# A two-layer graph kernel on eight cores: ScalarE requests the adjacency rows in its own DMA queue, and three phases take their degrees later

## The chip, the cores and the metric

The kernel runs on the 8 cores of one Trainium2 chip. Each core computes 512 of the 4096 output rows and all cores run the same program on rotated inputs. No data passes between cores. The metric is the device time of the slowest core in microseconds (us).

## What is computed

The reference is two graph layers over a dense 4096 x 4096 adjacency matrix in float32, 256 features wide. Cut to what matters:

```python
deg  = adj.sum(axis=1)                              # layer 0
dinv = (deg + 1.0) ** -0.5
aug  = dinv[:, None] * (adj + eye) * dinv[None, :]
x    = layernorm(x + relu(aug @ x @ w0))
# layer 1: two gated aggregations, one of them an attention over the edges
h    = x @ W_sa
e    = where(adj != 0, exp(-leaky_relu(h @ a_left + (h @ a_right).T)), 0)
x_a  = (e / (e.sum(axis=1, keepdims=True) + 1e-5)) @ h
x_b  = adj @ (x @ W_gcnb) + b_gcnb
x    = layernorm(x + sigmoid(gate_a * x_a + gate_b * x_b))
```

Each core needs the result of layer 0 for all 4096 nodes, so each reads the whole adjacency matrix once for the products; `dinv` needs row sums before a node may be used.

## The kernel before

**Products.** Float32 operands are split in two float32r parts, high and low: ScalarE copies a block to `part_hi` (`high`, L1032), VectorE subtracts (`part_lo`, `low`, L725), and TensorE (PE) makes three products of them with the stationary `sta_hi` and `sta_lo` (L569). A **unit** is one piece of work that passes all three engines in the same order. An `L` unit of phases 0 to 5 is 2 node tiles of 128 by 512 target columns: 12 matmuls of 128x512 for each of two column halves. Y units multiply transposed x with the first weight (L646).

**Phases.** Layer 0 adds over source nodes in seven phases: tiles 0 to 4, 4 to 8, 8 to 12, 12 to 16, 16 to 20, 20 to 24, and 24 to 32. Units have numbers over the whole program; phase 0 starts at unit 2, phases 1 to 5 at units 18, 35, 52, 69 and 86, the last at 104. A phase can start only when `dinv` of its tiles is known and the tiles are scaled: `roots` on GpSimd (POOL, L1172) gives `dinv`, `stationary_high` on ScalarE (L1041) gives `sta_hi`, `stationary_low` on VectorE (L770, four instructions in a phase) gives `sta_lo`.

**Degrees.** The sum of a row has two sources. Its part from the phase's first column on comes from row pieces, 64 in all, of 128 rows by 1024 (12 of them 512) columns: they are loaded to four places `pieces` and summed by ScalarE with an accumulating copy (`row_sum`, L1017), 16 of them in phase 0 and 12 in phase 1. The rest comes out of the blocks that pass anyway: POOL adds them into `deg_left` (`left_sum`, L1163, two instructions a unit), and PE folds that with a few one-column matmuls (`left_degrees`). VectorE's `degrees(k + 1)` (L759, L762) joins both. `AHEADS` says how many units before the end of phase k this is due; it also sets where `roots` and the `sta` steps stand (`STA_HIGH`, `STA_LOW`) and up to which unit the row pieces are spread over the phase (`phase_steps`).

**Buffers.** The blocks go round through six places `raw`. SyncE requests a block for a place once `low`, and where there is one `left_sum`, of the unit that held it are done. At the start 16 blocks are loaded for the first degrees (`START_SUMS`); ten of them stay in SBUF, six of these in the places that transposed x takes later. Where tiles of `raw` hold the diagonal, POOL adds the identity before `high` may read (`diagonal`, L1150).

**Who requests what.** All transfers are requested by SyncE, in one order of steps: in phase 0 it is block, row piece, block, row piece, and so on. Before the n-th row piece it waits until ScalarE has summed piece n - 4 (`row_done`). Transposed x is requested at the seventh unit of each phase (`XT_AT`), after a wait for the blocks that stayed in its place.

Of the kernel before, what the change touches and what calls it, by code (L numbers as in the profile page):

```python
# [30 lines left out]
P = 128  # L31
# [9 lines left out]
LAST = len(PHASES) - 1  # L41
# [3 lines left out]
PIECE, PIECES = 1024, 4  # L45
# [48 lines left out]
XT_LOADS = [(0, 4, -1), (4, 8, -1), (8, 12, 1), (12, 16, 2), (16, 20, 3), (20, 24, 4), (24, 32, 5)]  # L94
XT_AT = 6
SETUP = 4
# [4 lines left out]

AHEADS = [3, 4, 5, 5, 5, 5]
STA_HIGH = {3: (1, 1), 4: (2, 1), 5: (3, 2)}
STA_LOW = {3: (1, 1, 1, 1), 4: (2, 1, 1, 1), 5: (3, 2, 1, 1)}

# [159 lines left out]
def two_layers(nc, x, xt, rows, blocks, own, w0, w_sa, w_sat, a_cols, w_gc, b_gc, w_sum, w_self, b_ab, eye, out):  # L265
    with ExitStack() as ctx:
# [163 lines left out]
        def _(sp):  # L430
            def load_row(r):
                st, _, c0, c1 = r
                n = ROW_INDEX[r]
                if n >= PIECES:
                    sp.wait_ge(row_done, n - PIECES + 1)
                sp.dma_start(pieces[:, n % PIECES, 0:c1 - c0], rows[st * P:(st + 1) * P, c0:c1]).then_inc(row_in[n % PIECES], 16)

            def load_xt(k):
                for b, (a, z, after) in enumerate(XT_LOADS):
                    if after == k:  # L440
                        if z > TILES - 4:
                            sp.wait_ge(rows_ready, 1)
                        if k > 0:
                            sp.wait_ge(lo_ready, max(u.n for u in UNITS if u.kind == "L" and u.stays and u.k <= min(k, 3)) + 1)
                        sp.dma_start(nodes[:, a:z, :], xt[:, a:z, :]).then_inc(xt_in[b], 16)
# [38 lines left out]
            for k in range(LAST + 1):  # L484
                for n, (what, step) in enumerate(phase_steps(k)):
                    if what == "unit" and step.n == START[k] + XT_AT:
                        load_xt(k)
                    if what == "row":
                        load_row(step)
                    elif step.kind in "LA" and not step.stays and not (k == 0 and step.i == 0):  # L490
                        load_block(step)
# [518 lines left out]
        @block.scalar  # L1010
        def _(act):
            def row_sum(r):
                st, w, c0, c1 = r
                n = ROW_INDEX[r]
                act.wait_ge(row_in[n % PIECES], 16 * (n // PIECES + 1))
                piece = pieces[:, n % PIECES, 0:c1 - c0]
                act.activation(piece, piece, ACT.Copy, accum_out=deg_parts[:, st, w:w + 1]).then_inc(row_done, 1)  # L1017
# [73 lines left out]
            for u in UNITS[:START[0] + 2]:  # L1091
                high(u)
            stationary_high(0, 0)
            stationary_high(0, 1)

            def keep_chunk_row(k):
# [3 lines left out]
            for k in range(LAST):  # L1100
                for what, step in phase_steps(k):
                    if what == "row":
                        row_sum(step)
                    else:
                        if step.n > START[0] + 1:
                            high(step)
                        if UNITS[step.n - 2].kind == "L" and UNITS[step.n - 2].row_summed and UNITS[step.n - 2].ends:
                            keep_chunk_row(k)
                        if step.n >= START[k] + 2 and UNITS[step.n - 2].kind == "Y":
                            keep_y(UNITS[step.n - 2].b)  # L1110
# [33 lines left out]
        def _(pool):  # L1144
# [55 lines left out]
            for k in range(LAST):  # L1200
                for u in UNITS[START[k]:START[k + 1]]:
                    for soon in UNITS[u.n + 1:u.n + 2]:
                        if soon.diagonal and 0 < soon.n - START[0] - 1 and soon.k < LAST:
                            diagonal(soon)
                            pool.drain()
# [68 lines left out]
```

## Time and profile before

| | us |
|---|---|
| median of 3 runs | 574.82 |
| lowest and highest | 573.85, 590.57 |
| profiled execution, slowest core's program | 574.63 |
| its span (core 7) | 572.8 |
| spans of the eight cores | 562.4 to 572.8 |

| engine, core 7 | busy us | share of the span |
|---|---|---|
| PE | 520.2 | 91% |
| VectorE (DVE) | 434.7 | 76% |
| ScalarE (ACT) | 312.4 | 55% |
| POOL | 251.3 | 44% |

The span is the time from the first to the last instruction of a core; the profiled execution's own time lies 1.8 us above it. A busy share is an average over stages; the digits of the 40 slices show PE at 90% or more from about 215 us on, but for a few slices of the last phase, and lower in several slices before. The DMA engines are at 90% or more in 12 of the 40 slices, 7 of these among the first 10.

### The profile page before, as it was taken

The page shows a single profiled execution, that of the slowest core. Times are in us where ns is not written, and L with a number is a line of the kernel's source. Part 1 is how long each engine was busy: PE and PEld are TensorE (multiplying, and loading weights), DVE is VectorE, ACT ScalarE, POOL GpSimd, SP SyncE. Part 2 cuts the span into 40 slices and gives each one's busy share as a digit, 9 for nine tenths or more (in the row PEclk, how much of TensorE's full clock was granted, in tenths as well). Part 3 has the DMA queues.
Part 4 walks back from the last instruction along what each step waited for, and adds up shares of the span by engine and source line. Part 5 has one row for each costly group of instructions (what it writes and reads, how often), then busy time and mean ns, then how long its engine had stood idle before and what let it go on. Part 6 is the DMA issues. An engine that isn't in the chain of part 4 may idle for free.

```text
span 572.8 us, 6778 instructions; the slowest of 8 cores (562.4 to 572.8 us)
## 1 busy us (share of the span) xinstructions
PE 520.2 (91%) x2378; PEld 432.2 (75%) x2378; DVE 434.7 (76%) x585; ACT 312.4 (55%) x425; POOL 251.3 (44%) x197
## 2 busy tenths in 40 slices
PE   2739898999699979999999999999899999989894
PEld 2737677788588858888888898888688877868683
DVE  2764458866877898689688858579989998898845
ACT  2107667475745655484374556346775395848511
POOL 0200667869969956489162200025330715408001
PEclk9757999999989989999999999999999999989898
DMA  8996999899389829795585926974254271310000
GB/s 206 351 311 191 301 318 321 287 263 360 124 251 340 277 70 338 229 359 188 166 302 165 364 100 252 338 257 157 75 220 153 96 258 73 148 73 2 1 1 37
DMA packets 31107, 119.15 MB, mean 208 GB/s; under 512 B 4064, under 2 KB 5088, under 8 KB 27488
## 3 DMA queue, kind: packets, MB, share of 16 engines
q1 hardware_dynamic: 31072, 118.71, 61.4%
q8 instruction: 19, 0.31, 0.2%
q14 instruction: 16, 0.13, 0.1%
HBM read 118.17 MB, written 0.52 MB: 207 GB/s over the span
## 4 chain that ended last, share of the span: by engine, by line
PE 42%; POOLq 18%; issue 18%; DVE 8%; POOL 7%; DMA 2%; ACT 2%; SPq 1%; DVEq 1%; ACTq 0%
PE bank_l L569 19%; PE bank_a L569 17%; POOLq L1167 10%; POOLq L1165 7%; POOL deg_left L1180 3%; DVE part_lo L725 3%; DMA raw<-in_blocks 2%; PE bank_e L646 2%; PE bank_e L569 2%; DVE agg L844 2%; DVE agg L739 1%; DVE sta_lo L770 1%; SPq L477 1%; POOL rstd L1194 1%; PE bank_t L663 1%
## 5 line engine op out<-in xcount | busy, mean ns | idle before, releaser
L725 DVE TENSOR_TENSOR part_lo<-raw,part_hi 128x1024 fp32r<-128x1024 f32 (+1 forms) x110 | 180.6, 1656 | 49.5 <-ACT part_hi L1032 48.9
L1032 ACT ACTIVATE part_hi<-raw 128x1024 fp32r<-128x1024 f32 (+1 forms) x110 | 135.5, 1243 | 102.0 <-POOL raw L1150 35.6
L1163 POOL TENSOR_TENSOR deg_left<-deg_left,raw 128x512 f32<-128x512 f32 x88 | 151.5, 1722 | 44.8 <-DMA raw<-in_blocks 34.4
L569 PE MATMUL bank_l<-part_hi,sta_hi 128*128 128x512 f32 x288 | 117.0, 407 | 13.6 <-DVE part_lo L725 11.1
L569 PE MATMUL bank_a<-part_hi,sta_hi 128*128 128x512 f32 x272 | 108.9, 401 | 8.3 <-DVE part_lo L725 8.2
L569 PE MATMUL bank_l<-part_lo,sta_hi 128*128 128x512 f32 x288 | 115.6, 402 | 0.0
L569 PE MATMUL bank_l<-part_hi,sta_lo 128*128 128x512 f32 x288 | 114.9, 400 | 0.0
L569 PE MATMUL bank_a<-part_lo,sta_hi 128*128 128x512 f32 x272 | 107.3, 394 | 0.0
L569 PE MATMUL bank_a<-part_hi,sta_lo 128*128 128x512 f32 x272 | 107.0, 394 | 0.0
L1180 POOL TENSOR_TENSOR deg_left<-deg_left,nodes 128x256 f32<-128x256 f32 x32 | 31.8, 1023 | 106.7 <-ACT deg_left L1059 106.7
L569 PEld LDWEIGHTS bank_l<-part_hi,sta_hi 128*128 128x128 f32 x288 | 56.0, 195 | 27.6 <-issue 11.7
L1017 ACT ACTIVATE pieces<-pieces 128x1024 f32<-128x1024 f32 (+1 forms) x64 | 62.0, 969 | 14.5 <-DMA pieces<-in_rows 14.5
L569 PEld LDWEIGHTS bank_a<-part_hi,sta_hi 128*128 128x128 f32 x272 | 51.8, 190 | 21.8 <-DVE part_lo L725 6.3
L569 PEld LDWEIGHTS bank_l<-part_hi,sta_lo 128*128 128x128 f32 x288 | 56.2, 195 | 12.3
L569 PEld LDWEIGHTS bank_l<-part_lo,sta_hi 128*128 128x128 f32 x288 | 56.3, 196 | 11.5
L569 PEld LDWEIGHTS bank_a<-part_hi,sta_lo 128*128 128x128 f32 x272 | 51.9, 191 | 11.2
L569 PEld LDWEIGHTS bank_a<-part_lo,sta_hi 128*128 128x128 f32 x272 | 51.9, 191 | 10.4
L739 DVE TENSOR_TENSOR agg<-bank_l,agg 128x512 f32<-128x512 f32 x52 | 34.0, 682 | 11.6 <-PE bank_l L569 11.1
L739 DVE TENSOR_TENSOR agg<-bank_a,agg 128x512 f32<-128x512 f32 x42 | 28.3, 686 | 15.6 <-PE bank_a L569 15.5
L1172 POOL TENSOR_TENSOR dinv<-degp,half 128x4 f32<-128x4 f32 (+1 forms) x7 | 10.5, 1500 | 66.5 <-DVE degp L762 47.4
L1150 POOL TENSOR_TENSOR raw<-raw,eye_sb 128x128 f32<-128x128 f32 x32 | 23.9, 768 | 32.9 <-DMA raw<-in_blocks 31.8
L569 PE MATMUL bank_e<-part_hi,sta_hi 128*128 128x512 f32 x80 | 32.6, 407 | 2.1 <-DVE part_lo L725 2.1
(145 smaller groups left out, 676.9 us busy)
## 6 DMA issues: line engine op xcount, KB each, us to landing
raw<-in_blocks SPq DMA_DIRECT2D x90, 512.0 KB, 8.8
pieces<-in_rows SPq DMA_DIRECT2D x52, 512.0 KB, 9.4
raw<-in_blocks SPq DMA_DIRECT2D x16, 1024.0 KB, 6.5
raw<-in_own SPq DMA_DIRECT2D x8, 1024.0 KB, 5.0
nodes<-in_xt SPq DMA_DIRECT2D x6, 512.0 KB, 6.6
nodes<-in_blocks SPq DMA_DIRECT2D x6, 512.0 KB, 15.5
pieces<-in_rows SPq DMA_DIRECT2D x12, 256.0 KB, 9.3
stay<-in_blocks SPq DMA_DIRECT2D x4, 512.0 KB, 18.6
```

Of the source, the lines that this page charges most:

```text
L569: ins = pe.matmul(banks[h][:], sta[:, s, h * P:(h + 1) * P], mov[:, cols], start=first and n == 0, stop=last and n == len(order) - 1)
L646: ins = pe.matmul(banks_of(u)[j // 2][:, (j % 2) * D:(j % 2 + 1) * D], sta[:, at], mov[:, h, :], start=h == 0 and m == 0, stop=h == H - 1 ...
L725: dve.tensor_tensor(part(part_lo, u), source(u), part(part_hi, u).bitcast(F32), ALU.subtract).then_inc(lo_ready, 1)
L739: dve.tensor_tensor(agg[:, u.i, h, :], banks[h][:], agg[:, u.i, h, :], ALU.add).then_inc(kept[h], 1)
L844: dve.tensor_tensor(start_sum, source(first) if s.done == 2 else start_sum, source(s), ALU.add).then_inc(dve_summed, 1 + (s.done == 2))
L1017: act.activation(piece, piece, ACT.Copy, accum_out=deg_parts[:, st, w:w + 1]).then_inc(row_done, 1)
L1032: act.activation(part(part_hi, u), source(u), ACT.Copy).then_inc(hi_ready, 1)
L1150: ins = pool.tensor_tensor(square, square, eye_sb[:], ALU.add)
L1163: ins = pool.tensor_tensor(to, p, q, ALU.add)
L1165: pool.drain()
L1167: pool.drain()
L1180: pool.tensor_tensor(val[:, r, :], val[:, r, :], nodes[:, RT * c + r, :], ALU.add).then_inc(added, 1)
```

## The change

Five edits, on four engines:

1. ScalarE requests the row pieces itself, in its own queue. The first four are requested after the last block of `START_SUMS` has landed; from then on `load_rows` requests ahead: before `row_sum` of piece n all pieces up to n + 3, and after the next `high` also piece n + 4.
2. SyncE requests blocks and transposed x alone.
3. `AHEADS` is 3 in the first three phases instead of 3, 4, 5. In phases 1 and 2 this moves `degrees`, `roots`, the `sta` steps and the last row pieces later.
4. Transposed x is requested at the third unit of phases 2, 3 and 4 instead of the seventh, and waits only for the block that lay in its own place.
5. POOL adds the identity two units ahead instead of one, and so before the `left_sum` that stood ahead of it.

```diff
-XT_AT = 6
+XT_AT = {0: 0, 1: 6, 2: 2, 3: 2, 4: 2, 5: 6}
-AHEADS = [3, 4, 5, 5, 5, 5]
+AHEADS = [3, 3, 3, 5, 5, 5]
...
         @block.sync
-            def load_row(r):
-                st, _, c0, c1 = r
-                n = ROW_INDEX[r]
-                if n >= PIECES:
-                    sp.wait_ge(row_done, n - PIECES + 1)
-                sp.dma_start(pieces[:, n % PIECES, 0:c1 - c0], rows[st * P:(st + 1) * P, c0:c1]).then_inc(row_in[n % PIECES], 16)
-
...
-                            sp.wait_ge(lo_ready, max(u.n for u in UNITS if u.kind == "L" and u.stays and u.k <= min(k, 3)) + 1)
+                            sp.wait_ge(lo_ready, max(u.n for u in UNITS if u.kind == "L" and u.stays and u.tiles[0] < min(16, z // 2)) + 1)
...
-                    if what == "unit" and step.n == START[k] + XT_AT:
+                    if what == "unit" and k < LAST and step.n == START[k] + XT_AT[k]:
                         load_xt(k)
-                    if what == "row":
-                        load_row(step)
-                    elif step.kind in "LA" and not step.stays and not (k == 0 and step.i == 0):
+                    if what == "unit" and step.kind in "LA" and not step.stays and not (k == 0 and step.i == 0):
                         load_block(step)
...
         @block.scalar
+            def load_row(n):
+                st, _, c0, c1 = ROWS[n]
+                if n >= PIECES:
+                    act.wait_ge(row_done, n - PIECES + 1)
+                act.dma_start(pieces[:, n % PIECES, 0:c1 - c0], rows[st * P:(st + 1) * P, c0:c1]).then_inc(row_in[n % PIECES], 16)
+
+            loaded = PIECES
+
+            def load_rows(upto):
+
+                nonlocal loaded
+                for n in range(loaded, min(upto, len(ROWS))):
+                    load_row(n)
+                loaded = max(loaded, upto)
+
             def row_sum(r):
                 st, w, c0, c1 = r
                 n = ROW_INDEX[r]
+                load_rows(n + PIECES)
                 act.wait_ge(row_in[n % PIECES], 16 * (n // PIECES + 1))
...
             for u in UNITS[:START[0] + 2]:
                 high(u)
+            raw_loaded(act, START_SUMS[-1])
+            for n in range(PIECES):
+                load_row(n)
             stationary_high(0, 0)
...
                     if what == "row":
                         row_sum(step)
+                        after = ROW_INDEX[step] + PIECES + 1
                     else:
...
                             keep_chunk_row(k)
+                        load_rows(after)
...
         @block.gpsimd
-                    for soon in UNITS[u.n + 1:u.n + 2]:
+                    for soon in UNITS[u.n + 2:u.n + 3]:
                         if soon.diagonal and 0 < soon.n - START[0] - 1 and soon.k < LAST:
```

The requests of SyncE from the 16 blocks of the start on, into phase 0 (L436 requests a row piece, L467 a block). Before:

```order
L475 DMA stay<-in_blocks 128x1024 x4
L436 DMA pieces<-in_rows 128x1024 x3
L467 DMA raw<-in_blocks 128x1024
L436 DMA pieces<-in_rows 128x512
L467 DMA raw<-in_blocks 128x1024
L436 DMA pieces<-in_rows 128x1024
L467 DMA raw<-in_blocks 128x1024
L436 DMA pieces<-in_rows 128x1024 x2
```

With the change:

```order
L468 DMA stay<-in_blocks 128x1024 x4
L460 DMA raw<-in_blocks 128x1024 x18
L438 DMA nodes<-in_xt 128x1024
L460 DMA raw<-in_blocks 128x1024 x10
L438 DMA nodes<-in_xt 128x1024
```

No row piece stands between two blocks any more. The row pieces are now among ScalarE's instructions. ScalarE from the first scaled tiles into phase 0, before:

```order
L1041 ACTIVATE sta_hi<-nodes,dinv 128x256 x4
L1017 ACTIVATE pieces,deg_parts<-pieces 128x1024 x3
L1032 ACTIVATE part_hi<-raw 128x1024
L1017 ACTIVATE pieces,deg_parts<-pieces 128x512
L1032 ACTIVATE part_hi<-raw 128x1024
```

With the change:

```order
L1007 DMA pieces<-in_rows 128x1024 x3
L1007 DMA pieces<-in_rows 128x512
L1048 ACTIVATE sta_hi<-nodes,dinv 128x256 x4
L1024 ACTIVATE pieces,deg_parts<-pieces 128x1024
L1007 DMA pieces<-in_rows 128x1024
L1024 ACTIVATE pieces,deg_parts<-pieces 128x1024
L1007 DMA pieces<-in_rows 128x1024
L1024 ACTIVATE pieces,deg_parts<-pieces 128x1024
L1039 ACTIVATE part_hi<-raw 128x1024
L1007 DMA pieces<-in_rows 128x1024
```

For each row sum there is now one request on ScalarE, in front of it or behind the next `high`. VectorE at the end of phase 1 and the start of phase 2 (L725 is `low`, L739 keeps a finished chunk, L759 and L762 are `degrees`, L770 is `sta_lo`), before from after `degrees` on:

```order
L725 TENSOR_TENSOR part_lo<-raw,part_hi 128x1024
L770 SCALAR_TENSOR_TENSOR sta_lo<-nodes,dinv,sta_hi 128x256
L725 TENSOR_TENSOR part_lo<-raw,part_hi 128x1024
L770 SCALAR_TENSOR_TENSOR sta_lo<-nodes,dinv,sta_hi 128x256 x3
L739 TENSOR_TENSOR agg<-bank_l,agg 128x512 x2
L725 TENSOR_TENSOR part_lo<-nodes,part_hi 128x1024 x2
```

With the change:

```order
L753 TENSOR_TENSOR degp<-degp,bank_t 128x4
L716 TENSOR_TENSOR part_lo<-raw,part_hi 128x1024 x2
L761 SCALAR_TENSOR_TENSOR sta_lo<-nodes,dinv,sta_hi 128x256 x4
L730 TENSOR_TENSOR agg<-bank_l,agg 128x512 x2
L716 TENSOR_TENSOR part_lo<-nodes,part_hi 128x1024 x2
```

The `low` of the last two units of phase 1 now stand together ahead of all four `sta_lo`, and `degrees` one unit later. The end of phase 2 reads the same with the change.

## Rows read from the trace of the kernel before

**Rows 1.** Spans of two cores: span, mean granted clock.

```profile
core 2: 570.5 us, clock 0.954
core 7: 572.8 us, clock 0.951
```

**Rows 2.** Windows of core 7: stretch, length, busy of PE, PEld, DVE, ACT, POOL, clock, DMA share, GB/s.

```profile
44.00:97.00 53.00, 49.64 (x201) 39.86 (x202) 30.42 (x35) 35.09 (x55) 29.73 (x19) 0.92 0.92 289
97.00:157.00 60.00, 53.60 (x252) 44.19 (x251) 45.05 (x45) 39.13 (x60) 48.14 (x32) 0.99 0.80 258
213.00:377.00 164.00, 164.00 (x789) 138.31 (x788) 125.76 (x134) 85.55 (x117) 61.77 (x43) 1.00 0.73 256
```

**Rows 3.** Windows of core 7 around the start of phase 0, same columns.

```profile
40.00:46.00 6.00, 3.43 (x12) 2.99 (x12) 2.03 (x8) 3.12 (x7) 1.02 (x1) 0.50 0.57 184
46.00:50.00 4.00, 4.00 (x11) 3.11 (x11) 1.23 (x1) 4.00 (x8) 0.00 (x0) 0.57 0.51 93
60.00:97.00 37.00, 33.64 (x143) 26.87 (x142) 23.75 (x26) 23.93 (x36) 28.05 (x18) 0.95 0.99 329
```

**Rows 4.** Timeline of SyncE's requests: start, length, what.

```profile
25.97 3.46 SPq L467 DMA_DIRECT2D raw<-in_blocks  x1
45.65 0.33 SPq L436 DMA_DIRECT2D pieces<-in_rows  x1
46.03 0.43 SPq L467 DMA_DIRECT2D raw<-in_blocks  x1
```

**Rows 5.** Timeline of PE, rows with a wait: in brackets the idle time before.

```profile
69.85 0.75 PE L569 MATMUL bank_a<-part_hi,sta_hi 128*128 128x512 f32 x1 [2.02 <-DVE part_lo L725]
80.80 0.50 PE L569 MATMUL bank_a<-part_hi,sta_hi 128*128 128x512 f32 x1 [0.87 <-DVE part_lo L725]
87.78 0.50 PE L569 MATMUL bank_l<-part_hi,sta_hi 128*128 128x512 f32 x1 [0.46 <-DVE part_lo L725]
100.91 0.47 PE L569 MATMUL bank_l<-part_hi,sta_hi 128*128 128x512 f32 x1 [1.96 <-DVE part_lo L725]
149.31 0.50 PE L569 MATMUL bank_a<-part_hi,sta_hi 128*128 128x512 f32 x1 [0.77 <-DVE part_lo L725]
155.99 0.77 PE L569 MATMUL bank_l<-part_hi,sta_hi 128*128 128x512 f32 x1 [3.67 <-DVE part_lo L725]
204.57 0.50 PE L569 MATMUL bank_a<-part_hi,sta_hi 128*128 128x512 f32 x1 [0.69 <-DVE part_lo L725]
209.84 0.73 PE L569 MATMUL bank_l<-part_hi,sta_hi 128*128 128x512 f32 x1 [2.25 <-DVE part_lo L725]
```

**Rows 6.** The chain that ended last: pairs of units at falling and at full clock.

```profile
209.84 7.33 PE bank_l L569 x24
222.61 5.44 PE bank_l L569 x24
```

**Rows 7.** Window of core 7 after the longest wait, columns of Rows 2.

```profile
156.00:162.00 6.00, 6.00 (x14) 4.74 (x15) 6.00 (x5) 3.72 (x8) 5.28 (x3) 0.50 0.35 84
```

**Rows 8.** One source line: the requests of row pieces, ns min/median/max.

```profile
L436 SPq DMA_DIRECT2D pieces<-in_rows x64: 327/428/1716, 19.4 to 313.0; - x64
```

**Rows 9.** Timeline of VectorE at the two first ends of a phase.

```profile
91.08 0.16 DVE L759 TENSOR_REDUCE degp<-deg_parts 128x4 f32<-128x20 f32 x1
94.47 4.00 DVE L770 SCALAR_TENSOR_TENSOR sta_lo<-nodes,dinv,sta_hi 128x256 fp32r<-128x256 f32 x4 [0.73 <-ACT sta_hi L1041]
142.18 2.35 DVE L725 TENSOR_TENSOR part_lo<-raw,part_hi 128x1024 fp32r<-128x1024 f32 x1 [1.07 <-ACT part_hi L1032]
149.18 4.38 DVE L770 SCALAR_TENSOR_TENSOR sta_lo<-nodes,dinv,sta_hi 128x256 fp32r<-128x256 f32 x3
153.48 1.27 DVE L739 TENSOR_TENSOR agg<-bank_l,agg 128x512 f32<-128x512 f32 x2
```

**Rows 10.** Timeline of POOL: the first `left_sum`, and the second `diagonal` of phase 1.

```profile
53.97 1.30 POOL L1163 TENSOR_TENSOR deg_left<-raw 128x512 f32<-128x512 f32 x1 [11.11 <-DMA raw<-in_blocks]
145.83 0.88 POOL L1150 TENSOR_TENSOR raw<-raw,eye_sb 128x128 f32<-128x128 f32 x2 [0.16 <-issue]
```

**Rows 11.** Waits of SyncE: who waited for whom, us in total, times, longest.

```profile
SPq L445 <- DVE part_lo L725: 22.1, 3, 13.5
```

More of the change, by code:

```diff
@@ L100 @@
 X_LOADS = [(0, 8, 0), (8, 24, 3), (24, 32, 6)]
-AHEADS = [3, 4, 5, 5, 5, 5]
-STA_HIGH = {3: (1, 1), 4: (2, 1), 5: (3, 2)}
-STA_LOW = {3: (1, 1, 1, 1), 4: (2, 1, 1, 1), 5: (3, 2, 1, 1)}
+AHEADS = [3, 3, 3, 5, 5, 5]
+STA_HIGH = {3: (1, 1), 5: (3, 2)}
+STA_LOW = {3: (1, 1, 1, 1), 5: (3, 2, 1, 1)}
 BATCHES = [(k, t, min(t + RT, PHASES[k][1])) for k in range(LAST + 1) for t in range(*PHASES[k], RT)]
@@ L1092, in _ @@
                 high(u)
+            raw_loaded(act, START_SUMS[-1])
+            for n in range(PIECES):
+                load_row(n)
             stationary_high(0, 0)
             stationary_high(0, 1)
+            after = 0
             def keep_chunk_row(k):
```

## The prediction

> **What bounds the kernel.** I read the cores first: core 7 is the slowest, core 2 is 2.3 us behind it [rows 1], so what core 7 alone loses is worth only about that much. Then the windows by phase: from 213 to 377 us PE is busy 164.00 of 164 us, so phases 3 to 5 are bound by PE and nothing that is moved there can gain. From 44 to 97 us PE is busy 49.64 of 53 us, from 97 to 157 us 53.60 of 60 [rows 2]. The change can act only there and up to 213 us; phase 6 has no row pieces and none of the moved steps.
>
> Third, PE's waits between 44 and 213 us: eight rows, 12.69 us together, all for `part_lo` [rows 5]. Three lie in phase 0 (3.35 us), one at the start of phase 1 (1.96), two at the end of phase 1 and the start of phase 2 (4.44), two a phase later (2.94). A wait costs more than itself: after it PE's granted clock falls from 2.4 to 1.2 GHz for a while. Two units took 7.33 us behind the 2.25 us wait, two others 5.44 us [rows 6], so that fall costs 1.9 us. Behind the 3.67 us wait the clock stands at 0.50 for the whole window of 6 us [rows 7], which costs 3 us, and with its edges 3.4. Three falls belong to these eight waits (at 69.85, 155.99 and 209.84): 1.9 + 3.4 + 1.9 = 7.2 us. **All that can be had is 12.7 + 7.2 = 19.9 us.** A unit at full clock is 5.44 / 2 = 2.72 us.
>
> Fourth, why phase 0 waits. From 60 to 97 us the DMA engines are at 0.99 of their time and move 329 GB/s, but from 40 to 46 us they are at 0.57 and from 46 to 50 us at 0.51 [rows 3]. SyncE asked for nothing from 29.4 us (25.97 + 3.46) to 45.65 us: it stood before a row piece until ScalarE had summed the first one, and the next block was asked for behind that, at 46.03 [rows 4]. POOL's first sum came at 53.97 after 11.11 us of waiting for its block [rows 10].
>
> **Phase 0, requests split over two queues.** SyncE no longer stands before a row piece, so the four free places of `raw` are asked for while the start's blocks still land, and the DMA engines lose their idle time of 6 x 0.43 + 4 x 0.49 = 4.5 us. All that phase 0 needs can land up to 4.5 us sooner. The three waits sum to 3.35 us and their clock fall to 1.9: 5.25 us is the upper end, nothing the lower. Against it stands ScalarE's new work. A request takes 0.33 us at least, 0.43 in the median, 1.72 at most [rows 8]; the nearest row for ScalarE is SyncE's own, and I take its median, since ScalarE asks one at a time. 16 x 0.43 = 6.9 us on top of 35.1 busy us makes 42.0 in the stretch in which PE works 49.6 [rows 2]: hidden on the mean, but not by much while row pieces follow each other, so PE will still meet a late `high` now and then. I take 3.5 of the 5.25.
>
> **The start of phase 1.** On VectorE the chain from `degrees` at 91.08 to PE's start at 100.91 is 9.8 us [rows 5, 9]. PE has four units, 10.9 us, from `left_degrees` on, so with VectorE in time the wait of 1.96 would be gone; with VectorE still close behind its inputs, nothing changes. I take 0.5, between 0 and 1.96.
>
> **The end of phase 1.** Here three edits meet. `diagonal` now comes before the last two `left_sum` instead of between them; so far its second pair ended at 146.7 and held up the last `low` [rows 10], and PE waited 0.77 for it: gone. SyncE's requests no longer queue behind row pieces, so POOL is earlier too. Degrees one unit later leave VectorE this chain, beginning when PE has ended the fifth last unit: half a kept chunk 0.7, `degrees` 0.4, two `low`, four `sta_lo`, a kept chunk 1.27, one `low`. A `low` took 1.2 to 2.35 us, a `sta_lo` 1.0 (4.00 / 4) to 1.46 (4.38 / 3) [rows 9]. That is 0.7 + 0.4 + 2.4 + 4.0 + 1.3 + 1.2 = 10.0 us at best and 0.7 + 0.4 + 4.7 + 5.8 + 1.3 + 1.7 = 14.6 at worst, against 10.9 us of PE: a wait of nothing to 3.7 us. I take 1.8, the middle. Gain: 0.77 + (3.67 - 1.8) + half of the 3.4 us fall = 4.4 us. At the upper end 7.8 are gained. At the lower end the last `low` is still late: then all four `sta_lo` stand behind it, one more than now, and the wait grows by 1.46 us.
>
> **The end of phase 2** gets the same chain in place of one that had six units of time. Again I take 1.8 for the wait instead of 2.25, nothing for the 0.69 and a quarter of a fall saved: 0.69 + 0.45 + 0.5 = 1.6 us; between a loss of 1.5 (a wait of 3.7) and a gain of 4.8.
>
> **Nothing** for transposed x: SyncE's 22.1 us of waits before it, up to 13.5 at a time [rows 11], delay blocks at the start of phase 3, but PE is without a wait there [rows 2]. The cover is the lead of several units that VectorE has; without it a block would be late by some us of those 13.5. Nothing for the requests of phases 3 to 5: ScalarE is busy 85.6 of 164 us [rows 2].
>
> **Sum.** 3.5 + 0.5 + 4.4 + 1.6 = 10.0 us off the profiled execution's 574.63 (span 572.8 and 1.8 around it): 564.6. That execution is 0.2 under the median of the runs, 574.82, so I say **565 us**. Core 2, 2.3 us lower now [rows 1], becomes the slowest if it gains less than 7.7 us; that moves the number by a microsecond or so and is in the range.
>
> **The Trainium skill, weighed.** The rows show DMA engines at 0.99 between 60 and 97 us [rows 3]; a second queue cannot add to that, and my sum takes only idle time from it. The Trainium skill says the same more strongly, in "DMA: Bandwidth & Descriptors", section "Issuing engines are not separate DMA queues": starting DMAs on several engines "will only save the time on the sequencer it takes to initiate the DMA". By that sentence alone phase 0 would give nothing and the sum would be 568.1 instead of 564.6. Idle time at 40 to 50 us, which comes from a wait on the requesting sequencer, is where I side with the row.
>
> **The rivals.**
>
> *A. The blocks pay for the rows (0.14).* In a busy stretch, ScalarE's requests keep up to four pieces in flight beside the blocks, and what was one line becomes two that share 329 GB/s. A block of 0.5 MB that took 1.6 us of the engines takes 3.2. What PE waits for is blocks, so phase 0 gives nothing and the wait at 100.91 stays; only the ends of phases 1 and 2 gain: 574.6 - 4.4 - 1.6 = 568.6, or 571 when their chains run slow too. For it: 0.99. Against it: the rows, too, are needed in time, and six blocks are already asked for by 29 us. The Trainium skill's section "Queues, rings and completion order" on the same page has each DMA engine take turns between the queues with work, which is this sharing. No row of this kernel shows two queues with data at work, so its price is the estimate here.
>
> *B. All clears (0.20).* The chains run at their short end and VectorE has its lead. Then 5.25 + 1.96 + 7.8 + 3 = 18 us go: 556.6; with one wait of 1 us left at each end, 559.
>
> *C. Late degrees bite (0.10).* The bunch of four `sta_lo` behind a late `low` costs more: -1.5 at the end of phase 1 and -1.5 at that of phase 2, with phase 0 as forecast: 574.6 - 4 + 3 = 573.6.
>
> *D. ScalarE becomes the bound: slower (0.08).* It decides from (49.6 - 35.1) / 16 = 0.91 us for each request in phase 0. The longest requests are 1.2 to 1.7 us [rows 8], those made while others wait. At 1.5 us ScalarE needs 35.1 + 24 = 59.1 us for phase 0 where the stretch took 53: 6.1 us later, and a clock fall of 1.9; in phase 1 39.1 + 18 = 57.1 of 60 us leaves nothing to gain. 574.6 + 6.1 + 1.9 = 582.6. For it: `high` and `row_sum` wait behind each request, and with them VectorE and PE. Against it: half of the requests took 0.43 us or less.
>
> **Chances and range.** Forecast 0.48 (its own range 561 to 568), A 0.14, B 0.20, C 0.10, D 0.08. Faster by over 2% is below 563.3, slower above 586.3; 2% is about what a measurement of this kernel can tell from no change. Faster: B, and a third of the forecast's: 0.36. Slower: half of D: 0.04. Within: 0.60. The range leaves out the low part of B and D: 557 to 574.
>
> **What would show it.** In the profile after: DMA share near 1 from 40 to 50 us; POOL's first `left_sum` near 44 us; no PE wait of 2 us in phase 0; requests on ScalarE with a median near 0.4 us; between phases 1 and 2 a PE wait under 3 us, and one about as long between 2 and 3. The forecast is wrong if requests on ScalarE take 0.9 us or more, if PE's waits in phase 0 stay, or if PE's waits at the two ends of phases add up to more than today's 7.4 us.

## The result and the profile after

| | before | changed |
|---|---|---|
| median, us | 573.43 (10 runs) | 571.39 (10 runs) |
| lowest and highest | 571.06, 607.05 | 570.14, 572.56 |
| profiled execution, us | 574.63 | 572.56 |
| spans of the cores | 562.4 to 572.8 | 560.5 to 570.8 |

The ratio of changed to before is 0.9963, with a 95% interval of 0.9948 to 0.9977: the kernel is faster by 0.37%, a fifth of the 1.7% that was forecast. (Comparisons here leave disturbed runs, such as the one of 607 us, out.)

The page of the changed kernel (its slowest core is core 5) gives the busy times, then the DMA queues with packets, megabytes and share of 16 engines:

```profile
PE 515.6 (90%) x2378; PEld 429.6 (75%) x2378; DVE 439.8 (77%) x585; ACT 310.8 (54%) x425; POOL 251.9 (44%) x197
...
q1 hardware_dynamic: 21856, 88.29, 45.0%
q10 hardware_dynamic: 9216, 30.41, 18.0%
```

The row pieces now have a queue of their own (q10). Where did the time go? The trace gives the first matmul of each phase on each core; the median over the eight cores of the time from one to the next is, in us:

| phase | before | changed | difference | forecast |
|---|---|---|---|---|
| 0 (with the wait before phase 1) | 55.1 | 56.8 | +1.7 | -4.0 |
| 1 (with the wait before phase 2) | 55.1 | 54.6 | -0.5 | -4.4 |
| 2 (with the wait before phase 3) | 51.0 | 49.6 | -1.3 | -1.6 |
| 3 | 47.8 | 47.5 | -0.4 | 0 |
| 4 | 49.2 | 49.1 | 0.0 | 0 |
| 5 | 51.2 | 51.2 | 0.0 | 0 |

The slowest core gained more than these medians say. On core 7, the slowest before, the first four phases changed by +3.0, 0.0, -4.1 and -0.5 us; now core 5 is the slowest, with 61.4 us for phase 0 where it had 54.1.

Phase 0 became longer. The table compares one execution of each kernel, and the traces of the experiments bear this line out: phase 0 takes 55.1 to 56.4 us in the medians of the eight kernels that read whole pieces without the second queue, the kernel before among them, and 56.8 to 58.3 in the four that have it in the order of the change. Phase 1 at -0.5 is not clear of this scatter: in e3 and e9 below, which leave phase 1 as changed, it takes 55.3 and 55.2 us.

The windows of core 5 show, in the columns of [rows 2], the busy times, then PE's granted clock, the DMA share and GB/s:

```profile
40.00:46.00 6.00, 3.43 (x9) 2.76 (x10) 2.09 (x8) 2.10 (x5) 3.61 (x4) 0.50 1.00 303
46.00:50.00 4.00, 4.00 (x15) 3.18 (x14) 0.00 (x0) 1.64 (x3) 2.38 (x2) 0.78 1.01 335
50.00:60.00 10.00, 5.75 (x20) 4.30 (x19) 5.14 (x5) 8.37 (x16) 2.66 (x3) 0.83 0.83 210
60.00:97.00 37.00, 32.54 (x138) 25.93 (x137) 21.83 (x24) 20.82 (x33) 16.50 (x11) 0.95 0.98 314
```

The same core in the kernel before, from 50 to 60 us:

```profile
50.00:60.00 10.00, 10.00 (x46) 8.29 (x45) 4.98 (x7) 6.17 (x10) 5.12 (x4) 1.00 0.98 272
```

Beside [rows 3], which are of core 7: the idle time of the DMA engines from 40 to 50 us is gone, as forecast, but from 50 to 60 us they now move only 210 GB/s, and PE is busy for 5.75 of those 10 us, where it was busy for all of them. The timeline of core 5 in the changed kernel (start, length, engine, line, operation, and in brackets the idle time before it and what ended it) says why:

```profile
45.60 1.06 ACT L1024 ACTIVATE pieces<-pieces 128x1024 f32<-128x1024 f32 x1 [2.00 <-DMA pieces<-in_rows]
...
49.11 1.06 ACT L1024 ACTIVATE pieces<-pieces 128x1024 f32<-128x1024 f32 x1 [2.36 <-DMA pieces<-in_rows]
...
51.48 1.06 ACT L1024 ACTIVATE pieces<-pieces 128x1024 f32<-128x1024 f32 x1 [1.21 <-DMA pieces<-in_rows]
...
52.53 1.04 ACT L1039 ACTIVATE part_hi<-raw 128x1024 fp32r<-128x1024 f32 x1
52.66 0.33 ACTq L1007 DMA_DIRECT2D pieces<-in_rows  x1
...
53.60 2.78 DVE L716 TENSOR_TENSOR part_lo<-raw,part_hi 128x1024 fp32r<-128x1024 f32 x2 [9.03 <-ACT part_hi L1039]
55.15 0.79 PE L560 MATMUL bank_a<-part_hi,sta_hi 128*128 128x512 f32 x1 [4.25 <-DVE part_lo L716]
```

ScalarE asks for its first four pieces only at 36 us, behind the start's work; SyncE had asked for its first at 19.4 [rows 8]. They land from 45.6 us on, at first 3.5 and 2.4 us apart beside the blocks, and `high` of a block that is long there stands behind three row sums in ScalarE's order. VectorE stands 9.03 us for it, PE 4.25 us. With VectorE late, places of blocks come free late, and the DMA engines are at 0.83 from 50 to 60 us. All eight cores have this wait at 53 to 55 us, 2.7 to 4.25 us long.

### The profile page after: what moved, and what is told of

The parts are those of the page before. It is cut to its first block, busy times and chain, and to the rows that moved or that the text cites. A ratio compares the mean times of both kernels' runs of the same rounds, so it can differ in the third digit from the quotient of the medians.

```text
span 570.8 us, 6778 instructions; the slowest of 8 cores (560.5 to 570.8 us)
## 1 busy us (share of the span) xinstructions
PE 515.6 (90%) x2378; PEld 429.6 (75%) x2378; DVE 439.8 (77%) x585; ACT 310.8 (54%) x425; POOL 251.9 (44%) x197
## 4 chain that ended last, share of the span: by engine, by line
PE 52%; DMA 11%; issue 11%; DVE 8%; POOL 7%; ACT 3%; SPq 3%; POOLq 3%; DVEq 1%; ACTq 0%
PE bank_a L560 23%; PE bank_l L560 23%; DMA pieces<-in_rows 7%; POOL deg_left L1194 5%; DVE part_lo L716 4%; DMA stay<-in_blocks 3%; PE bank_e L637 3%; DMA raw<-in_blocks 2%; SPq L468 2%; DVE agg L730 1%; SPq L470 1%; PE bank_e L560 1%; ACT pieces L1084 1%; DVE sta_lo L761 1%; POOL rstd L1208 1%
## 5 line engine op out<-in xcount | busy, mean ns | idle before, releaser
L716 DVE TENSOR_TENSOR part_lo<-raw,part_hi 128x1024 fp32r<-128x1024 f32 (+1 forms) x110 | 183.4, 1686 | 44.8 <-ACT part_hi L1039 44.4
L1177 POOL TENSOR_TENSOR deg_left<-deg_left,raw 128x512 f32<-128x512 f32 x88 | 148.5, 1688 | 30.2 <-DMA raw<-in_blocks 18.1
L560 PE MATMUL bank_l<-part_hi,sta_hi 128*128 128x512 f32 x288 | 115.6, 402 | 11.2 <-DVE part_lo L716 8.5
L560 PE MATMUL bank_l<-part_lo,sta_hi 128*128 128x512 f32 x288 | 113.9, 396 | 0.0
L1194 POOL TENSOR_TENSOR deg_left<-deg_left,nodes 128x256 f32<-128x256 f32 x32 | 34.8, 1117 | 102.0 <-ACT deg_left L1066 102.0
L560 PEld LDWEIGHTS bank_l<-part_hi,sta_hi 128*128 128x128 f32 x288 | 55.2, 192 | 24.8 <-issue 7.2
L560 PEld LDWEIGHTS bank_l<-part_hi,sta_lo 128*128 128x128 f32 x288 | 55.2, 192 | 12.0
L560 PEld LDWEIGHTS bank_a<-part_lo,sta_hi 128*128 128x128 f32 x272 | 51.9, 191 | 10.5
L1186 POOL TENSOR_TENSOR dinv<-degp,half 128x4 f32<-128x4 f32 (+1 forms) x7 | 12.2, 1742 | 75.5 <-DVE degp L753 55.5
```

The lines of the kernel that those rows point to most:

```text
L560: ins = pe.matmul(banks[h][:], sta[:, s, h * P:(h + 1) * P], mov[:, cols], start=first and n == 0, stop=last and n == len(order) - 1)
L716: dve.tensor_tensor(part(part_lo, u), source(u), part(part_hi, u).bitcast(F32), ALU.subtract).then_inc(lo_ready, 1)
L1177: ins = pool.tensor_tensor(to, p, q, ALU.add)
L1186: pool.tensor_tensor(dinv[:, a:b], degp1[:, a:b], half[:, 0:b - a], ALU.pow).then_inc(dinv_ready, 1)
L1194: pool.tensor_tensor(val[:, r, :], val[:, r, :], nodes[:, RT * c + r, :], ALU.add).then_inc(added, 1)
```

## The experiments

Beside each ratio to the kernel before (95% interval) stands what the traces show. "Core mean" is the mean of the eight cores' spans over all runs of a kernel, against that of the runs before beside them; in most sets of runs it scatters less than the slowest core, which sets the time. A phase time of an experiment is the median of the cores in its one profiled execution. The one of the kernel before is a quick one: its core mean, 566.85 us, is as low as the lowest of the 62 runs of this kernel that the ratios here use (566.86 to 571.7, on average 568.7 to 569.3), so in sum the phases of an experiment read about 2 us too long beside the table. Whether the chip or chance made it quick was not settled.

**The parts alone**

e1: the kernel before with the requests of row pieces moved to ScalarE, and nothing else of the change.

```
 (from the changed kernel)
-AHEADS = [3, 3, 3, 5, 5, 5]
+AHEADS = [3, 4, 5, 5, 5, 5]    (STA_HIGH, STA_LOW likewise)
-XT_AT = {0: 0, 1: 6, 2: 2, 3: 2, 4: 2, 5: 6}    (and its wait)
+XT_AT = {0: 6, 1: 6, 2: 6, 3: 6, 4: 6, 5: 6}
-for soon in UNITS[u.n + 2:u.n + 3]:
+for soon in UNITS[u.n + 1:u.n + 2]:
```

> The kernel before with one edit: ScalarE requests the row pieces, exactly as in the change; degrees, diagonal, transposed x and roots stand as before. Theory T (the first row pieces come late: requested at 36 us and sharing the DMA engines with six blocks, they hold up the first high behind them, so PE waits 3 to 4 us at 54 us and the freed DMA time is lost again between 50 and 60): the wait at 54 us is there on every core, phase 1 starts at 99 us or later (98.2 before), and this edit alone gives 0 to +1.5 us: 573 to 575. Rival A (blocks pay for the rows all through the busy stretch): the loss is spread over many small waits between 60 and 97 us, with no single one at 54. Rival B (the queue is where the 2 us came from): 571.5 or less.

581.15 us, 1.0106 (1.0084 to 1.0128), core mean +1.08%. The queue alone is a loss, and a larger one than either theory gave: phases 0 to 3 take 2.7, 1.8, 2.3 and 1.0 us more than in the table. All cores wait 2.7 to 4.7 us at 55 to 57 us, and five again for 0.6 to 2.7 us at 79 to 88.

e2: the kernel before with all of the change but the queue; `load_row` stays with SyncE.

> The kernel before with the other edits of the change and without the second queue: AHEADS 3 in the first three phases, transposed x earlier, identity two units ahead; SyncE still requests the row pieces. Theory T: the gain of the change sits here, above all at the end of phase 2 (wait of 1.3 to 2.3 us gone); phase 0 as before (phase 1 starts at 98.2), the wait at the end of phase 1 not smaller (3.5 to 5 us); total 570 to 572. Rival B: nothing or slower, 573 to 575, since blocks still queue behind row pieces.

571.17 us, 0.9942 (0.9921 to 0.9963), core mean -0.42%. The whole gain of the change is here. The ratio of the two kernels' ratios is 1.002 and the intervals overlap, so on top of the other edits the queue costs between nothing and about 0.5%. Why it costs 1% by itself and so little here was not settled. One difference: in e1 SyncE stands 12 us in front of transposed x of phase 2, and in the kernel before 5.1 us; the change takes this stand away. No run has the queue with that edit alone.

e5, e6 and e13: one edit each of these, on the kernel before.

```
e5  AHEADS = [3, 3, 3, 5, 5, 5], with STA_HIGH and STA_LOW as changed
e6  for soon in UNITS[u.n + 2:u.n + 3]:    (the diagonal one unit sooner)
e13 XT_AT = {0: 0, 1: 6, 2: 2, 3: 2, 4: 2, 5: 6}, and the wait of its own place
```

> The kernel before with one edit: AHEADS is 3 in phases 1 and 2. Theory U (of the edits without the second queue, this one brings the gain: in phase 2 the degrees come behind the identity and nothing of the next phase is late): phase 2 gets 1.2 to 1.8 us shorter, phase 1 the same within 0.5, total 0.4 to 0.6% below the kernel before. Rival (it needs the identity two units ahead, else roots and the scaled tiles stand behind a late high): phase 1 or 2 gets longer and the total is the same as before or above it.

> The kernel before with one edit: POOL adds the identity two units ahead. Theory U: the short waits of 0.7 to 1.5 us ahead of the last unit of phases 1 and 2 go, the longer waits at the start of phases 2 and 3 stay; 0.1 to 0.3% below the kernel before. Rival (it is this edit that removes the wait of phase 2): 0.4% or more below, phase 2 shorter by over 1 us.

> The kernel before, with the early requests for transposed x alone (XT_AT and the wait for the blocks of its own place). Theory N (as forecast: nothing waits for transposed x): ratio 0.9985 to 1.0015, and the start of every phase within 0.5 us of before. Theory X (the difference between the early degrees alone, -0.34%, and all edits but the queue, -0.58%, is transposed x): ratio 0.996 to 0.9985. Theory C (the 2 MB of transposed x now fall into stretches that blocks and row pieces need): ratio above 1.002.

e5: 572.81 us, 0.9966 (0.9954 to 0.9979), core mean -0.28%. e6: 575.98 us, 1.0003 (0.9985 to 1.002). e13: 572.01 us, **0.9941 (0.9920 to 0.9962)**, core mean -0.31%. Transposed x, which the forecast had at nothing, brings as much in the slowest core as e2 does whole. (In the core mean the three single edits, -0.28, +0.07 and -0.31%, add up to about e2's -0.42.) The windows of core 7 from 157 to 165 us and SyncE's requests ahead of them, first of the kernel before:

```profile
152.66 0.33 SPq L436 DMA_DIRECT2D pieces<-in_rows  x1
158.14 0.33 SPq L445 DMA_DIRECT2D nodes<-in_xt  x1
158.51 0.43 SPq L467 DMA_DIRECT2D raw<-in_blocks  x1
...
157.00:165.00 8.00, 8.00 (x26) 6.34 (x25) 6.76 (x7) 2.72 (x6) 4.28 (x3) 0.68 0.60 178
```

and then of e13:

```profile
153.50 0.33 SPq L436 DMA_DIRECT2D pieces<-in_rows  x1
153.88 0.43 SPq L467 DMA_DIRECT2D raw<-in_blocks  x1
155.06 0.33 SPq L436 DMA_DIRECT2D pieces<-in_rows  x1
155.43 0.57 SPq L467 DMA_DIRECT2D raw<-in_blocks  x1
...
157.00:165.00 8.00, 8.00 (x24) 6.30 (x25) 7.20 (x6) 5.67 (x10) 7.40 (x5) 0.66 1.01 326
```

Before, SyncE stands with the request for transposed x from 153.0 to 158.14 us, and the blocks behind it wait although their places are free; the DMA share is 0.60, and POOL has work for 4.28 of 8 us. In e13 the blocks are asked for at 153.9 and 155.4, the share is 1.01, POOL is busy for 7.40. In the kernel before POOL then runs behind until the end of phase 2, where `dinv` of the next phase stands in its order. These are its rows there, on core 7, before and then e13:

```profile
189.42 2.09 POOL L1163 TENSOR_TENSOR deg_left<-deg_left,raw 128x512 f32<-128x512 f32 x1
191.67 1.86 POOL L1150 TENSOR_TENSOR raw<-raw,eye_sb 128x128 f32<-128x128 f32 x2 [0.16 <-issue]
193.69 1.02 POOL L1172 TENSOR_TENSOR dinv<-degp,half 128x4 f32<-128x4 f32 x1 [0.16 <-issue]
```

```profile
191.95 1.93 POOL L1172 TENSOR_TENSOR dinv<-degp,half 128x4 f32<-128x4 f32 x1 [2.71 <-DVE degp L762]
```

So the supply of one phase's first units is paid at the end of that phase. Phase 2 of core 7 falls from 53.8 to 50.3 us and phase 3 from 49.1 to 48.6. On the other seven cores phase 2 changes by between +0.2 and -1.7 us, in the median by -0.4. `dinv` starts 1.8 to 3.7 us behind the degrees on three cores before (2, 3 and 7) and on one in e13 (3.0 us). This fits a gain of 0.59% in the slowest core and 0.31% in the mean; it was read from one profiled execution of each. e6, which keeps the late transposed x and has the time of the kernel before, shows it on all eight cores: `dinv` 3.1 to 7.4 us behind the degrees, and phase 2 at 53.7 us in the median.

Waits of PE before phase 3, over the eight cores: before 1.1 to 2.3 us on seven of them, e13 0.7 to 2.2 on seven, e5 1.3 to 2.6 on four; e2 and the changed kernel have none over 0.4 us. Neither edit alone clears it. e2 has both and the diagonal sooner; whether it needs that one too was not tried.

**Phase 0**

e3: the changed kernel, but SyncE asks for the first four pieces at about 19 us. e9: the changed kernel with `ROWS_AFTER = 2`, which puts the first row sums behind two more `high`.

```
e3  (SyncE, behind the blocks of the start; the same four loads leave ScalarE)
+for n in range(PIECES):
+    st, _, c0, c1 = ROWS[n]
+    sp.dma_start(pieces[:, n, 0:c1 - c0], rows[st * P:(st + 1) * P, c0:c1]).then_inc(row_in[n], 16)
e9
-ROWS_AFTER = 0
+ROWS_AFTER = 2
```

> The changed kernel, but the first four row pieces are requested by SyncE behind the start's blocks, at 19 us, and ahead of the first block of phase 0; ScalarE requests all later ones. Theory T: the wait at 54 us (2.7 to 4.3 us and a clock fall of 1.7 to 3.4) is gone or under 1 us, phase 1 starts 3 to 5 us sooner than in the changed kernel (about 95), total 566 to 568. Rival A: phase 0 is bound by the rate of the DMA engines, so the wait only moves to a later unit and phase 1 starts at 98 to 99 us; total 571.

> The changed kernel, but the row pieces of phase 0 begin two units later (ROWS_AFTER = 2), so that high of the next units stands ahead of the first row sums on ScalarE. Theory O (the new wait at 53 to 55 us is one of order: ScalarE stands with high behind three row sums whose pieces come late): that wait, 2.7 to 4.25 us on all cores, falls below 1 us, phase 0 takes 1.5 to 3 us less than 56.8 (median of the cores), and the run is 569 to 570.5 us where the changed kernel has 571.4. Theory W (phase 0 is bound by the bytes that all cores read): the wait only moves to a later unit, phase 0 stays within 0.8 us of 56.8, the run within 0.25% of the changed kernel.

e3: 571.24 us, 0.9935 (0.9913 to 0.9956); the wait at 54 us is gone (two cores keep one of under 1 us at 50 and 53), and waits of 1.4 to 3.5 us stand at 63 to 65 instead; phase 0 takes 55.9 us. e9: 573.34 us, 0.9953 (0.9935 to 0.9971), phase 0 56.3 us. The row of 50 to 60 us and PE's longest wait, core 5 of e9:

```profile
50.00:60.00 10.00, 10.00 (x46) 8.28 (x45) 5.85 (x6) 8.29 (x14) 5.97 (x4) 1.00 1.00 291
...
78.08 0.67 PE L560 MATMUL bank_l<-part_hi,sta_hi 128*128 128x512 f32 x1 [3.68 <-DVE part_lo L716]
```

With the order mended, PE is busy for all ten microseconds and the DMA engines too. But as much is missing 24 us later: five cores wait 3.5 to 4.1 us at 78 or 79 us. The order mostly decides where in phase 0 the wait stands: phase 0 is at most 0.9 us shorter than in the changed kernel, and both intervals overlap that kernel's.

e8 and e11: row pieces of phase 0 are loaded and summed over their first 256 columns only, so that the degrees are not those of the reference; e8 on the changed kernel, e11 on the kernel before.

```
 (in the load and in the row sum)
+if n < ROWS_UPTO[1]:
+    c1 = c0 + 256
```

> The changed kernel, but the 16 row pieces of phase 0 are loaded and summed over their first 256 columns only (the degrees of phase 1 are then incomplete); 5.5 MB less is read before 97 us, and ScalarE has some 10 us less to do. Theory W (phase 0 is bound by the bytes that it reads at some 315 GB/s, whoever requests them): PE's waits in phase 0 and at the start of phase 1 go, phase 0 takes 50 to 52 us instead of 56.6, total 564 to 567. Rival (latency and order of requests bind, not bytes): waits of 2 us or more stay between 54 and 97 us and phase 0 takes 55 us or more.

> The kernel before, but each row piece of phase 0 is loaded and summed over its first 256 columns only (the degrees come out wrong), as in the run of the changed kernel with quarter pieces, which took 563.6 us with 48.7 us for phase 0. Theory W (phase 0 is bound by bytes, whoever asks for them): phase 0 falls from 55.1 to 48 to 49.5 us here too, without the second queue; the run is 564.5 to 568 us. Theory Q (SyncE's one order of requests binds phase 0): phase 0 stays above 51.5 us, and the run above 569 us.

e8: 563.62 us, 0.98 (0.9782 to 0.9819), phase 0 48.7 us. e11: 567.83 us, 0.9855 (0.9828 to 0.9882), phase 0 48.6 us, **with SyncE's one order and no second queue**. Core 5 of e8:

```profile
46.00:50.00 4.00, 4.00 (x16) 3.25 (x15) 1.84 (x2) 2.89 (x8) 3.54 (x4) 0.83 0.40 125
50.00:60.00 10.00, 10.00 (x45) 8.13 (x45) 7.71 (x8) 5.37 (x13) 5.19 (x3) 1.00 0.80 202
60.00:92.00 32.00, 32.00 (x147) 26.59 (x146) 28.91 (x28) 21.56 (x41) 24.42 (x15) 1.00 0.91 259
```

Between the first matmul of phase 0 (42.2 to 44.1 us) and that of phase 1, no core of either kernel has a PE wait over 0.4 us left; at the first matmul of phase 1 one core of e11 has 1.2 us. Phase 0 is bound by the bytes that it reads. A quarter of a piece also shortens ScalarE's row sums, which these two runs do not separate; but from 60 to 97 us ScalarE has 7 to 10 us of idle time on every core of the kernel before in front of row pieces and blocks that have not landed. The mean of the eight cores says the same: from 60 to 97 us they move 320 GB/s each before, 311 changed, at DMA shares of 0.98 and 0.97. A second queue lets a core ask sooner, but it carries no more here.

**The start of phase 2**

The timeline of the changed kernel, core 5, POOL, VectorE, ScalarE and PE:

```profile
144.58 3.53 POOL L1177 TENSOR_TENSOR deg_left<-deg_left,raw 128x512 f32<-128x512 f32 x2 [0.16 <-issue]
148.27 1.80 POOL L1186 TENSOR_TENSOR dinv<-degp,half 128x4 f32<-128x4 f32 x1 [0.16 <-issue]
...
145.04 0.16 DVE L753 TENSOR_TENSOR degp<-degp,bank_t 128x4 f32<-128x4 f32 x1
145.11 4.08 DVE L716 TENSOR_TENSOR part_lo<-raw,part_hi 128x1024 fp32r<-128x1024 f32 x2
151.05 4.88 DVE L761 SCALAR_TENSOR_TENSOR sta_lo<-nodes,dinv,sta_hi 128x256 fp32r<-128x256 f32 x4 [1.85 <-ACT sta_hi L1048]
...
150.11 1.71 ACT L1048 ACTIVATE sta_hi<-nodes,dinv 128x256 fp32r<-128x256 f32 x4 [4.54 <-POOL dinv L1186]
...
158.37 0.77 PE L560 MATMUL bank_l<-part_hi,sta_hi 128*128 128x512 f32 x1 [3.71 <-DVE part_lo L716]
```

The degrees are ready at 145.2, but POOL is in a `left_sum` until 148.1, so `dinv` starts 3.1 us late. VectorE stands 1.85 us and then has all four `sta_lo` in one piece of 4.88 us. With the old 3, 4 and 5 units some of them stood between the `low`.

e4: the changed kernel with `dinv` ahead of that `left_sum`. e10: the changed kernel in which `left_sum` adds only 8 of its 512 columns in those of the last four units of phase 1 that it sums (two of them). e7: e2 with 3, 4, 3 units.

```
e4  if u.n == START[k + 1] - AHEADS[k] + (k != 1):    (was + 1, ahead of roots)
e10 if u.k == 1 and u.n >= START[2] - 4:
        to = to[:, 0:8]
        terms = [(to, b[:, 0:8]) for b in tile]
e7  AHEADS = [3, 4, 3, 5, 5, 5]
    STA_HIGH = {3: (1, 1), 4: (2, 1), 5: (3, 2)}
    STA_LOW = {3: (1, 1, 1, 1), 4: (2, 1, 1, 1), 5: (3, 2, 1, 1)}
```

> The changed kernel, but in phase 1 POOL takes roots for phase 2 one unit earlier, ahead of the last left_sum instead of behind it. Theory T2 (the wait of 2.9 to 5.6 us at the start of phase 2 is there because dinv comes behind a left_sum of 3.5 us on POOL): it shrinks by 2 to 3 us on every core, phase 1 gets 2 to 3 us shorter, total 568.5 to 570. Rival (VectorE's own chain of two low, four sta_lo, a kept chunk and a low sets the wait): it shrinks by under 1 us, total 571.

> The changed kernel, but in the last four units of phase 1 left_sum on POOL adds only 8 of its 512 columns (the degrees of phase 2 come out wrong). Theory P (POOL's dinv, which stands behind a left_sum of 3.5 us, sets the start of sta_lo): dinv comes about 3 us sooner, VectorE no longer waits the 1.9 us for sta_hi, and the PE wait at the start of phase 2 falls by 1.5 to 2.5 us on most cores, from 2.9 to 5.6 us. Theory V (the four sta_lo in a bunch behind two low on VectorE set it): dinv is sooner but the PE wait falls by less than 0.7 us. If the wait goes altogether, neither VectorE nor a block was behind it. The run: 569.5 to 570.5 us by P, 571 to 571.5 by V.

> The kernel with all edits but the second queue, and AHEADS 3, 4, 3 instead of 3, 3, 3. Theory V (the wait of 3.2 to 6.3 us at the start of phase 2 is a chain on POOL and VectorE that needs one more unit of time): with roots ahead of the last left_sum and degrees one unit sooner the wait falls to under 2 us, phase 1 is 2 us shorter, total 0.3% below the same kernel with 3, 3, 3. Rival (the degrees themselves are late, since the row pieces come late): the wait stays at 3 to 5 us and the time is the same.

e4: 573.34 us, 0.997 (0.9954 to 0.9987), no gain. The wait is gone on cores 0, 4 and 5 and is 3.2 to 5.1 us on the others; there POOL runs behind as a whole: the last diagonal of the phase, in front of which a `left_sum` stands, held ScalarE's `high` for 3.7 to 5.4 us, and `dinv` behind it starts 1.8 to 4.0 us after the degrees. e10: 569.55 us, 0.9881 (0.9849 to 0.9914). Phase 1 falls from 54.6 to 51.9 us and phase 2 from 49.6 to 47.6. Core 0:

```profile
143.95 1.02 POOL L1189 TENSOR_TENSOR dinv<-degp,half 128x4 f32<-128x4 f32 x1 [0.16 <-issue]
...
153.70 0.47 PE L560 MATMUL bank_l<-part_hi,sta_hi 128*128 128x512 f32 x1 [1.89 <-DVE part_lo L716]
```

The waits before phase 2 fall from 2.9 to 4.8 (one of 5.6) to 1.9 us at most. Counted from the first matmul of phase 1, `dinv` starts at 43.5 to 47.0 us in the changed kernel and at 40.8 to 42.9 in e10, and phase 2 at 53.6 to 56.3 and at 50.2 to 52.4. POOL is what the start of phase 2 waits for. That it does so through `dinv` alone is not shown, since e10 takes work away in front of `dinv` and of the diagonal alike. e7: 570.76 us, 0.9923 (0.9905 to 0.9941), core mean -0.62%; the wait stays at 3.3 to 3.7.

e12: e7 with `dinv` of phase 2 one unit sooner. e14: the same with the diagonal of phase 1 one unit sooner too.

```
e12 if u.n == START[k + 1] - AHEADS[k] + (k != 1):
e14 for soon in UNITS[u.n + 2 + (k == 1):u.n + 3 + (k == 1)]:
```

> The changed kernel without the second queue, with the degrees of phases 1, 2, 3 due 3, 4, 3 units ahead, and in phase 1 dinv on POOL one unit sooner, ahead of a left_sum of 3.5 us and a diagonal of 1.7 us which stand before it (571 us without this last edit, where VectorE waits 2.9 us for sta_hi). Theory P (dinv sets the start of phase 2): the PE wait at the start of phase 2 falls from 3.3 to 3.7 us to 1 to 2 us on most cores, phase 1 takes 53 to 54 us where it took 55.2, and the run is 568.5 to 570 us. Theory V (VectorE's own chain sets it): the wait stays above 2.8 us and the run at 570.5 to 571.2 us. Theory G (as on some cores of the changed kernel with the same edit): the diagonal that is now later holds high of a unit, the wait stays on half of the cores, and the run is at 570 to 571.5.

> The kernel of the run with 3, 4, 3 units and dinv one unit sooner (570.4 us, PE wait at the start of phase 2 of 2.5 us), with the diagonal of phase 1 on POOL also one unit sooner, so that both stand ahead of the left_sum of 3.7 us. Theory P (POOL's order holds what is left): high no longer waits for the diagonal, VectorE's wait of 1.9 us behind it goes, the PE wait at the start of phase 2 falls below 1.5 us, phase 1 takes 53 us or less, the run is 568.5 to 570 us. Theory V (VectorE's four sta_lo, of 5.9 us in sum, between four low): the wait stays at 2 us or more and the run within 0.15% of 570.4.

e12: 570.38 us, **0.9903 (0.9875 to 0.9931)**, core mean -0.74%: the lowest ratio of a kernel that sums all columns, faster than the kernel before and than the changed one (its interval ends below 0.9948, where the other's begins), though not told apart from e7. The wait is 2.5 us on six cores, 2.9 and 3.4 on two, between what theory P and V gave, and phase 1 takes 54.1 us. e14: 573.22 us, 0.9962 (0.9942 to 0.9981): both theories missed. POOL on core 4 of e14:

```profile
134.59 1.17 POOL L1150 TENSOR_TENSOR raw<-raw,eye_sb 128x128 f32<-128x128 f32 x2 [4.93 <-DMA raw<-in_blocks]
135.92 3.52 POOL L1163 TENSOR_TENSOR deg_left<-deg_left,raw 128x512 f32<-128x512 f32 x2 [0.16 <-issue]
139.60 1.86 POOL L1150 TENSOR_TENSOR raw<-raw,eye_sb 128x128 f32<-128x128 f32 x2 [0.16 <-issue]
141.62 1.02 POOL L1172 TENSOR_TENSOR dinv<-degp,half 128x4 f32<-128x4 f32 x1 [0.16 <-issue]
```

POOL is past its data: it waits 4.93 us for a block that has not landed, with a `left_sum` and `dinv` queued behind. `dinv` starts 5.2 us behind the degrees, where on the same core of e12 it follows them at once, at 134.06; counted from the start of phase 1 it comes 5 us later. The wait before phase 2 is 3.2 to 3.7 us on seven cores. Yet phase 1 is not longer than e12's (53.7 us against 54.1): the time is lost behind it, in phases 2 and 3, with 1.2 and 1.5 us more. How POOL's lateness gets there was not shown.

## Where the prediction was right and where it failed

The direction came true and the size did not: 0.37% where 1.7% was forecast. Two terms carry the miss, phase 0 and the end of phase 1, and in both a step of the reasoning failed.

- **Phase 0, -3.5 us: failed.** The step that fell is "All that phase 0 needs can land up to 4.5 us sooner", from the idle DMA time between 40 and 50 us. That time was used, and the wait moved to 54 us; where it was kept from there (e3, e9) it moved to 64 and 79. The measured term is +1.7 us in the medians of the cores. The 4.5 us were also the reading of one core: from 46 to 50 us core 7 has a DMA share of 0.51, but five of the eight cores have 0.97 or more. e11 shows what the stretch is worth to a kernel that reads less: 6.5 us, with no queue added. The stretch of 60 to 97 us at 0.99 [rows 3] was the row to read: where the engines are full until the phase ends and run on with blocks of the next, an early gap is one of many places where the same bytes can wait.
- **The rule set aside.** The Trainium skill, "DMA: Bandwidth & Descriptors", section "Issuing engines are not separate DMA queues", has it that starting DMAs on several engines saves only the sequencer's time. The traces agree with it on what the queue gives: 311 GB/s a core with it, 320 without, from 60 to 97 us. The forecast weighed this and preferred the row of idle time; with nothing for phase 0 it would have been 568.1 us, nearer to the 571.4 measured.
- **ScalarE's requests: right that they are hidden**, though not for the reason given. ScalarE is busy 310.8 us with 64 requests more, against 312.4. The forecast named the point where they would hurt, 0.91 us each, and they take 0.33. What it did not price is the order: `high` behind three row sums.
- **Start of phase 1, -0.5:** before, PE waits there on all cores, 1.4 to 2.4 us. Changed, the wait is 2.0 or 2.1 on two and 0.7 or less on six, but e2, with no second queue, has 1.9 to 2.4 on all. VectorE's chain was not shorter: from `dinv` to PE's start it takes 9.4 to 10.6 us, before 9.3 or 9.4. So PE came later to it. The step missed its cause, and what it gave went under in phase 0.
- **End of phase 1, -4.4: failed**, measured -0.5, and 0.0 on core 7. The step was "POOL is earlier too": the chain summed for VectorE has no term for `dinv`, which was taken to be in time. In the order of the change `dinv` stands behind a whole `left_sum` of two instructions, 3.53 us on core 5 ([rows 10] show one instruction, 1.30). The wait before phase 2 was to fall from 3.67 to 1.8 us, at worst to stay at 3.7; it is 2.9 to 5.6, over 3.7 on five cores. What did come true is the small wait ahead of the last unit: 0.77 us in [rows 5], gone on all cores. Without the sums (e10) phase 1 takes 2.7 us less, and phase 2 2.0 less. Two slips do not decide anything: the gain's terms add up to 4.3, and the last `low` of the worst case is taken at 1.7 us where [rows 9] have 2.35. And a unit is 12 matmuls in all, six for each column half, as the 24 of two units in [rows 6] are counted.
- **End of phase 2, -1.6: right** in size in the medians, -1.3, and in part by luck: on core 7, from whose rows it was worked out, it is -4.1. And the wait went altogether, where 1.8 us of it were to stay, and not by the due time alone: e5 leaves it on four cores.
- **Transposed x, 0: failed in size.** "PE is without a wait there" was read from a window of phases 3 to 5 on one core, while SyncE's 22.1 us [rows 11] lay in part at 153 to 158 us, where POOL's lead is made. Alone it is worth 0.59% (e13).
- **The rivals.** The median of 571.39 us lies nearest to the upper value of rival A (571 us), the profiled execution's 572.56 to rival C (573.6). A's bound, the bytes, is borne out. Its picture of late blocks does not fit the wait at 54 us, where the block was there and the pieces were late. Of C, the bunch of four `sta_lo` is there (4.88 us), but it stands behind a late `dinv`, and C's loss at the end of phase 2 is a gain. B and D did not come about: phase 0 did not clear, and requests take 0.33 us.
- **The signs named beforehand.** A DMA share near 1 from 40 to 50 us and POOL's first sum near 44 us (it came at 41.84) were seen, and said nothing about the time. A wait under 3 us before phase 2 was seen on one core only (2.9; the others 3.3 to 5.6), and before phase 3 there was none over 0.4. "If PE's waits in phase 0 stay" was the sign that decided.

## To carry to other kernels

An idle gap of the DMA engines is worth something only if the phase around it is not bound by bytes: halve or quarter one stream before adding a queue. A wait in front of a transfer that nobody needs yet is not free because nobody waits for that transfer: ask what stands behind it in the queue, and follow that work to the end of the phase. When a step with a due time is moved, move its whole chain over every engine's order (here `dinv` on POOL), but never past the landing of what it reads; and look at all cores, since the slowest one had a wait that the medians hardly show.

## What the hardware showed that was not expected

A request on ScalarE's own queue runs beside its arithmetic: the row at 52.66 above lies inside the activation of 52.53 to 53.57, and the trace's group of all 64 gives minimum, median and maximum in ns:

```profile
L1007 ACTq DMA_DIRECT2D pieces<-in_rows x64: 334/334/800, 36.0 to 305.6; - x64
```

The forecast had taken 0.43 us of the engine's time for each.
